# The first group norm in two parts, and shorter filling products ahead of the last stage

### What does this kernel compute?

```
x = x + conv(groupnorm(x))            # conv: 4x4 windows of shifted pixels, one 16x16 matrix
# triangle update; a = LN(groupnorm(x)), b_ = LN(z2), c = LN(z3), over 64 channels
z12, z13 = lin(a)*sigmoid(lin(a)), lin(a)*sigmoid(lin(a))
p2, p3   = lin(b_)*sigmoid(lin(b_)), lin(c)*sigmoid(lin(c))
z = einsum('bikc,bkjc->bijc', p2, z12) + einsum('bikc,bjkc->bjic', p3, z13)
z = elu(sigmoid(lin(a)) * lin(LN(z)))
x = x + z
```

### Which lines change?

The statistics of the first twelve chunks suffice for the norm of pair 1 (blocks 1 and 5, with their neighbours). Its means, variances and root are now computed between the statistics of chunks 12 and 13 and after; its products stand in TensorE's order after units 12 and 13 of p2. The mix begins with the four chunks of pair 1. The other pairs' norm follows: its products stand between slots 0 and 1 and between slots 2 and 3 of the mix, and its VectorE work ahead of the statistics of slot 0. The pieces of the z2 statistics move to later slots. The filling products go from 4 + 5 + 4 of 512 columns to 6 + 7 + 6 of 128 columns.

```diff
@@ -181,7 +181,7 @@
         cols = arena.take(2 * NNORM + 1)
         eps = arena.take(1)
         x_mv = arena.take(WB * 2)
-        gq = arena.take(8 * WB)
+        gq = arena.take(11 * WB)
         tuples = [arena.take(RUNS * 3) for _ in range(2)]
         spare = arena.take(192)
         std = [arena.take(RUNS) for _ in range(2)]
@@ -199,7 +199,7 @@
         X_B, X_A, X_Z, X_S = range(0, 8), range(8, 12), range(12, 14), range(14, 16)
         xr = ([B[:, n * CHUNK:(n + 1) * CHUNK] for n in range(8)] + [in_A(n) for n in range(4)]
               + [Z[:, n * CHUNK:(n + 1) * CHUNK] for n in range(2)] + [S[1], S[2]])
-        MIX_ORDER = [*X_S, *X_A, *X_Z, *X_B]
+        MIX_ORDER = [*X_B[4:], *X_S, *X_A, *X_Z, *X_B[:4]]
 
         s3 = [B[:, (QUADS - 1) * Q_SIZE + k * CHUNK:][:, 0:CHUNK] for k in range(2)]
 
@@ -273,14 +273,16 @@
         z_sums, sum_z, squares = ps[:, 0:2 * BANK], bank[0], bank[1]
         rstd_dve = bank[7][:, 0:HALF]
         out_bank = [bank[2 + k % OUT_BANKS] for k in range(STEPS)]
+        late_bank, early = 1, gq[:, 6 * WB:]
         NCONST = 16 * 8
 
         P_AMONG_X = [0, 1, 7]
 
-        MIX_WB = [3, 2, 0, 1]
+        MIX_WB = [1, 3, 2, 0]
+        EARLY_WB, EARLY_AFTER = MIX_WB[0], 3 * PER_WB - 1
 
         GN_STATS = CHUNKS_SET // 2
-        MIX_STATS = {GN_STATS + 1: 13, GN_STATS + 2: 22, GN_STATS + 3: MIXSLOTS - 1}
+        MIX_STATS = {GN_STATS + 1: 19, GN_STATS + 2: 25, GN_STATS + 3: MIXSLOTS - 1}
 
         BY_DVE = [UNITS_SET + e for e in (6, 7)]
         DVE_SCALES = [UNITS_SET + e for e in range(12, UNITS_SET, 3)]
@@ -559,12 +561,12 @@
                 def keep_clock(n, b):
 
                     for _ in range(n):
-                        pe.matmul(bank[b], ident, view(ident, 0, [[0, UNIT], [1, P]]), start=True, stop=True)
-
-                def group_mean(x, o, n):
+                        pe.matmul(bank[b][:, 0:P], ident, ident, start=True, stop=True)
+
+                def group_mean(x, o, n, b=small_bank):
 
                     pe.wait_ge(gn_in, n)
-                    o = bank[small_bank][:, o:o + WB]
+                    o = bank[b][:, o:o + WB]
                     g = [gmat[:, k * P:(k + 1) * P] for k in range(5)]
                     pe.matmul(o, g[0], x, start=True, stop=False)
                     pe.matmul(o[:, 0:1], g[1], x[:, 0:1], start=False, stop=False)
@@ -660,17 +662,28 @@
                     if u + 2 < UNITS_SET // 2:
                         turn(u + 2)
                     project(u)
-                group_mean(view(x_mv, 0, [[2, WB]]), 0, 1)
-                group_mean(gq[:, 0:WB], WB, 2)
-                pe.wait_ge(gn_in, 3)
-                pe.matmul(bank[small_bank][:, 2 * WB:3 * WB], fcw, gq[:, WB:2 * WB], start=True, stop=True).then_inc(gn_mm, 1)
+
+                    if u == 12:
+                        group_mean(view(x_mv, 0, [[2, WB]]), 0, 1)
+                    if u == 13:
+                        group_mean(early[:, 0:WB], WB, 2)
+
+                def group_shift(of, b, n):
+                    pe.wait_ge(gn_in, n)
+                    pe.matmul(bank[b][:, 2 * WB:3 * WB], fcw, of[:, WB:2 * WB], start=True, stop=True).then_inc(gn_mm, 1)
 
 
                 half = UNITS_SET // 2
                 pe.wait_ge(lin_r, half)
+                group_mean(view(x_mv, 0, [[2, WB]]), 0, 3, late_bank)
+                group_shift(early, small_bank, 4)
                 for m in range(MIXSLOTS):
                     k, part = MIX_ORDER[m // 2], m % 2
                     pe.wait_ge(mixw_r, MIX_WB.index(k // PER_WB) + 1)
+                    if m == 1:
+                        group_mean(gq[:, 0:WB], WB, 5, late_bank)
+                    if m == 3:
+                        group_shift(gq, late_bank, 6)
                     if m == 2:
 
                         pe.wait_ge(bias_r, 1)
@@ -690,9 +703,9 @@
                         pe.wait_ge(x1_r, MIXSLOTS - 1 + u - half)
                     project(u)
                     if u == half:
-                        group_mean(gq[:, 0:WB], 3 * WB, 4)
+                        group_mean(gq[:, 0:WB], 3 * WB, 7)
                     if u == half + 1:
-                        group_mean(gq[:, 0:WB], 4 * WB, 5)
+                        group_mean(gq[:, 0:WB], 4 * WB, 8)
 
                 for e in range(2, 8):
                     turn(UNITS_SET + e)
@@ -714,11 +727,11 @@
                 pe.wait_ge(gated, ALL_SLOTS)
                 triangle(B, channel_major, A, channel_major, z_2)
                 pe.wait_ge(z_2, NTRI)
-                keep_clock(4, small_bank)
+                keep_clock(6, small_bank)
                 pe.wait_ge(sq_r, NTRI)
-                keep_clock(5, small_bank)
+                keep_clock(7, small_bank)
                 pe.wait_ge(u_var, 1)
-                keep_clock(4, small_bank)
+                keep_clock(6, small_bank)
 
 
                 for k in range(STEPS + 2):
@@ -827,18 +840,20 @@
                         copy_turned(u + 2)
                     if u == 5:
                         root(3)
-                act.wait_ge(gn_var, 1)
-                act.activation(gq[:, 2 * WB:3 * WB], gq[:, 2 * WB:3 * WB], ACT.Sqrt).then_inc(gn_root, 1)
+                for n, of in enumerate((early, gq)):
+                    act.wait_ge(gn_var, n + 1)
+                    act.activation(of[:, 2 * WB:3 * WB], of[:, 2 * WB:3 * WB], ACT.Sqrt).then_inc(gn_root, 1)
                 root(GN_STATS)
 
-                act.wait_ge(bias_r, 1)
                 for m in range(MIXSLOTS):
                     k, part = MIX_ORDER[m // 2], m % 2
                     wb, h0 = k // PER_WB, k % PER_WB * MIX_H
                     to_cols, to_rows = xr[k][:, 0:CHUNK // 2], xr[k][:, CHUNK // 2:CHUNK]
                     act.wait_ge(m_bn, m + 1)
+                    of = early if wb == EARLY_WB else gq
+                    act.wait_ge(bias_r, 1 if wb == EARLY_WB else 2)
                     at = (2 + 2 * (m % 3)) * BANK
-                    bias = [gq[:, 3 * WB + w:3 * WB + w + 1] for w in (wb, wb + WB // 2)]
+                    bias = [of[:, 3 * WB + w:3 * WB + w + 1] for w in (wb, wb + WB // 2)]
                     act.activation(to_cols[:, part * BANK:(part + 1) * BANK], ps[:, at:at + BANK], ACT.Identity, bias=bias[0])
 
                     for b in range(2):
@@ -861,7 +876,7 @@
 
                 for u in range(half, UNITS_SET):
                     if u == half + 2:
-                        act.wait_ge(gn_var, 2)
+                        act.wait_ge(gn_var, 3)
                         act.activation(t_a, t_b, ACT.Sqrt).then_inc(gn_root, 1)
                     sigmoid(u)
                     copy_turned(u + 2)
@@ -1008,6 +1023,7 @@
 
 
                 dve.memset(eps, EPS).then_inc(eps_r, 1)
+                dve.memset(x_mv, 1.0)
                 p_stats(0)
                 dve.wait_ge(const_l, NCONST)
                 fcb = cols[:, 2 * NNORM:2 * NNORM + 1]
@@ -1039,6 +1055,36 @@
 
                 half = UNITS_SET // 2
                 gm, q = gq[:, 4 * WB:5 * WB], gq[:, 0:WB]
+                rs = gq[:, 2 * WB:3 * WB]
+                first = dict(of=early, b=small_bank, at=(0, 1))
+                second = dict(of=gq, b=late_bank, at=(2, 4))
+
+                def group_square(of, b, at):
+                    dve.wait_ge(gn_mm, at[0] + 1)
+                    gm, q = of[:, 4 * WB:5 * WB], of[:, 0:WB]
+                    link(dve.tensor_copy(gm, bank[b][:, 0:WB]))
+                    link(dve.tensor_tensor(q, view(x_mv, 0, [[2, WB]]), gm, ALU.subtract))
+                    link(dve.tensor_tensor(q, q, q, ALU.mult))
+                    dve.tensor_tensor(q, q, view(x_mv, 1, [[2, WB]]), ALU.add).then_inc(gn_in, 1)
+
+                def group_var(of, b, at):
+                    dve.wait_ge(gn_mm, at[1] + 1)
+                    dve.tensor_scalar(of[:, 2 * WB:3 * WB], bank[b][:, WB:2 * WB], EPS, None, ALU.add).then_inc(gn_var, 1)
+
+                def group_weights(of, n, pairs):
+                    dve.wait_ge(gn_root, n)
+                    rs = of[:, 2 * WB:3 * WB]
+                    link(dve.reciprocal(rs, rs))
+                    dve.tensor_tensor(of[:, WB:2 * WB], rs, of[:, 4 * WB:5 * WB], ALU.mult).then_inc(gn_in, 1)
+                    for pair in pairs:
+                        for wb in (pair, pair + WB // 2):
+                            ins = dve.scalar_tensor_tensor(mix_w[wb], fcw, rs[:, wb:wb + 1], ident, ALU.mult, ALU.add)
+                        ins.then_inc(mixw_r, 1)
+
+                def group_bias(of, b, n):
+                    dve.wait_ge(gn_mm, n)
+                    dve.tensor_scalar(of[:, 3 * WB:4 * WB], bank[b][:, 2 * WB:3 * WB], -1.0, fcb, ALU.mult, ALU.add).then_inc(bias_r, 1)
+
                 norm_after = {}
                 p_norm_of(0)
                 for k in range(NXCHUNK):
@@ -1056,31 +1102,23 @@
                         dve.wait_ge(x_bn, 4 * (k + 1))
                         for wb in (k // PER_WB, k // PER_WB + WB // 2):
```

(46 more changed lines are left out.)

### Where does the old version spend its time?

How to read it: one execution, slowest core, us unless ns; L and a number is a source line. 1 busy time by engine, 2 the same in 40 slices (tenths; PEclk the granted TensorE clock), 3 DMA queues, 4 the chain that set the end, 5 groups by cost and what they waited for, 6 DMA issues and landing times.

```text
span 478.3 us, 12276 instructions; the slowest of 8 cores (468.8 to 478.3 us)
## 1 busy us (share of the span) xinstructions
PE 407.2 (85%) x4778; PEld 311.0 (65%) x4778; DVE 375.2 (78%) x945; ACT 276.9 (58%) x574; POOL 279.8 (59%) x243
## 2 busy tenths in 40 slices
PE   0686666997988799899998999988979998998993
PEld 0265554332333688677786898777768788993893
DVE  2899998687999764787769991799949986897495
ACT  0145763464767566677786354766737673343595
POOL 0599792420624729999800480588938851982197
PEclk9999797897999579999999999999979999998997
DMA  7999991299998518566957700555345407407835
GB/s 216 331 340 342 343 310 70 88 228 358 289 314 290 193 34 318 176 201 206 298 167 250 264 31 1 179 178 172 132 145 177 145 39 172 97 1 204 235 133 219
DMA packets 48752, 94.28 MB, mean 197 GB/s; under 512 B 18740, under 2 KB 35510, under 8 KB 41016
## 3 DMA queue, kind: packets, MB, share of 16 engines
q1 hardware_dynamic: 27448, 72.54, 47.2%
q10 hardware_dynamic: 21248, 20.97, 13.6%
HBM read 68.34 MB, written 25.17 MB: 196 GB/s over the span
## 4 chain that ended last, share of the span: by engine, by line
PE 61%; DVE 10%; ACT 6%; issue 4%; DMA 3%; POOL 2%; ACTq 2%; POOLq 0%; DVEq 0%
PE ps L609 18%; PE ps L634 11%; PE ps L624 8%; DVE arena L935 6%; PE ps L681 6%; PE ps L592 5%; PE ps L582 5%; DMA arena<-x 3%; PE ps L562 3%; POOL arena L555 2%; ACT arena L845 2%; ACT arena L842 2%; ACTq L853 1%; PE ps L743 1%; DVE arena L1006 1%
## 5 line engine op out<-in xcount | busy, mean ns | idle before, releaser
L493 POOL TENSOR_TENSOR arena<-arena 128x512 f32<-128x512 f32 x126 | 153.3, 1234 | 153.2 <-DVE arena L953 76.8
L609 PE MATMUL ps<-arena 64*64 64x128 f32 (+1 forms) x2560 | 116.6, 287 | 7.4 <-issue 6.5
L609 PEld LDWEIGHTS ps<-arena 64*64 64x64 f32 (+1 forms) x2560 | 93.6, 151 | 19.9 <-issue 14.4
L781 ACT ACTIVATE arena<-ps 128x512 f32<-128x512 f32 x96 | 57.4, 598 | 57.4 <-PE ps L609 50.1
L1001 DVE TENSOR_TENSOR arena<-ps,arena 128x512 f32<-128x512 f32 x80 | 54.8, 686 | 37.6 <-ACT arena L781 36.2
L773 ACT ACTIVATE arena<-ps 128x512 f32<-128x512 f32 x128 | 75.9, 595 | 3.7 <-PE ps L582 2.2
L986 DVE TENSOR_TENSOR arena<-arena 128x512 f32<-128x512 f32 x73 | 71.7, 992 | 0.5 <-POOL arena L493 0.3
L681 PE MATMUL ps<-arena 128*128 128x512 f32 x128 | 64.6, 652 | 5.8 <-ACT arena L845 5.5
L935 DVE BATCH_NORM_STATS2 arena<-arena 128x6 f32<-128x128 f32 x256 | 53.6, 281 | 11.9 <-DMA arena<-z 11.9
L496 POOL TENSOR_TENSOR arena<-arena 128x512 f32<-128x512 f32 x55 | 59.6, 1084 | 4.3
L634 PE MATMUL ps<-arena 128*128 128x128 f32 x512 | 58.2, 276 | 2.6 <-DVE arena L1001 1.4
(11 more groups left out here) (123 smaller groups left out, 456.4 us busy)
## 6 DMA issues: line engine op xcount, KB each, us to landing
arena<-z SPq DMA_DIRECT2D x24, 1024.0 KB, 6.8
arena<-x SPq DMA_DIRECT2D x16, 1024.0 KB, 21.3
x_cols<-arena ACTq DMA_DIRECT2D x16, 512.0 KB, 4.3
x_rows<-arena ACTq DMA_DIRECT2D x16, 512.0 KB, 5.6
arena<-x_cols SPq DMA_DIRECT2D x8, 1024.0 KB, 6.1
arena<-x_rows SPq DMA_DIRECT2D x8, 1024.0 KB, 5.1
sg_d<-arena ACTq DMA_DIRECT2D x16, 256.0 KB, 4.7
arena<-x_cols SPq DMA_DIRECT2D x16, 256.0 KB, 6.7
```

Of the source, the lines that this page charges most:

```text
L493: pool.tensor_tensor(x, x, factor_ap(unit, shift_p, shift_3, shift_x), ALU.add).then_inc(shifted, 1)
L609: ins = pe.matmul(o, x, w, start=True, stop=True)
L781: act.activation(dst, src, ACT.Sigmoid).then_inc(sig, 1)
```

### How fast was the old version?

| | us |
|---|---|
| time, median of 3 runs | 479.42 (479.09 to 480.71) |
| the profiled execution | 480.09, span of its slowest core 478.3 |
| spans of the eight cores | 468.8 to 478.3 |
| VectorE busy, 75 to 84 us, then 84 to 89 us | 6.57 of 9, then 2.34 of 5 |
| granted TensorE clock in the same two stretches | 0.63, then 0.65 |
| the same, 89 to 112 us and 128 to 157 us | 0.99 and 0.98 |
| products of 128 columns (L634), from 417.80 us on | 108 records in 12.22 |

### What did the forecast say?

It took TensorE's own filling products as the bound ahead of the last stage and no gain at the first norm (+5 - 4 = +1): 479.4 - 6 + 1 = 474.4 us, 8 times in 10 between 470.5 and 477.8.

### Faster or slower?

Run time went up by 1.3%.

The changed kernel takes 485.75 us (median of 4 runs) against 479.25 us: ratio 1.0128, 95% interval 1.0091 to 1.0165. I had forecast 474.4 us, faster. One of the four runs, of 525.83 us, had all cores of one die at a granted clock near 0.80; it and the experiments' runs of that kind are in the medians but in no ratio.

What follows compares the result with a forecast made beforehand.

Steps and rivals of the forecast that it cites:

- The filling products: Ahead of the last stage: shorter products let the transposes start 4.3 to 6.5 us earlier, the end with them; -6 us.
- The step that failed: In the mix: z2 statistics pieces come later, so the 4.50 us wait for their load goes; -4 us.
- The rival that I named: Last stage at half clock, most of the 6 us lost; mix 5 us late, load still waited for: 481 us; slower, 0.05.
- The fear that short products leave the clock low: Last stage: TensorE too idle, clock at half level as it starts, eating most of the 6 us.
- The later start on the mix: First norm: VectorE's first statistics of the mix at 90 instead of 85.44; +5 us.
- the two waits that I named: First norm: VectorE waits some 2 us for the mean behind unit 12's products; later norm products wait behind slots 0 and 2.
- My sum: Whole kernel: 479.4 - 6 + 1 = 474.4 us, the +1 being +5 and -4.
- about 80: Start of the mix: its first product comes at about 80 us, earlier than 81.65.

### Why was the prediction wrong?

**The main cause.** The new order puts four chunks of pair 1 ahead of the chunks of x whose buffers three z2 chunks need (X_S and X_Z in the diff). Their x1 stores go out 8 slots later, the z2 loads behind those stores land after VectorE wants the data, and it waits, with the mix behind it. The kernel before with the new order alone (with its matrices and z2 pieces in step) took 488.09 us against 477.72, ratio 1.0227; VectorE's waits for z2 went from 4.6 to 10.6 us on the median core. The changed kernel with two chunks of pair 1 first instead of four had no such wait on any core and took 474.43 us, ratio 0.9962 instead of 1.0128. The norm in two parts with the short filling products, in the old order (and with the late part's products all ahead of slot 0), took 474.84 us, ratio 0.9934.

**The step that failed.** I had written that "the pieces of z2 statistics come later, and the wait of 4.50 us for their load goes: -4". I moved only the reader. The same line of the diff moves the writer as well: a load starts when the last store from its buffer has landed, and that store is issued when its slot is done. The pieces of the first of these z2 chunks moved 6 slots (from slots 10 to 13 to slots 16 to 19), the stores that free its buffer 8 slots. The last chunk's pieces stayed at slots 28 to 31 while its buffer's stores moved from slots 13 and 15 to slots 21 and 23: a load that had been in time (started at 129.60 on core 0) now started at 156.94 on core 5 and was waited for. So the term was +6 us of waits on the median core and not -4, and with the order alone the median core's span grew by 7.7 us. The slowest core, which is the one that counts, grew by 10.7; that excess is not in the waits for z2, as two cores that waited as long ended 5 us or more earlier, and its cause stays open. The gain of 4 us was there to be had in another order: with two chunks of pair 1 first, no core waited for z2 at all.

**The rival that I named.** It had a low clock in the last stage, a late mix and the load waited for "all the same". It had the late mix right and came nearer to the time (481 us), but not by its mechanism: the last stage gained its 5 to 6 us, and the load was waited for much longer than before, not as long.

**The filling products: right.** I had put 6 us on them. Alone they gave 473.53 us against 477.72, ratio 0.9892 (0.9856 to 0.9929), or 5.2 us. On the slowest cores the stretch from first filling product to first transpose went from 12.96 to 6.46 us, on the median core from 11.3 to 6.4; core 0, which I had read, was one of two of the eight with 12.9 us or more; the others had 11.2 or 11.3. The fear that short products leave the clock low did not come true: the granted clock from the first transposes on was 0.94 in the changed kernel (450 to 483 us) and 0.93 before (445 to 478 us), and that stretch took 33.4 us in both.

**The later start on the mix: right in time, too dear in price.** I said 90 us for VectorE's first statistics and +5 us. They came at 92.33 on core 5, through the two waits that I named: 1.89 us for the early mean and 4.28 us for the late part's second mean, whose products stand behind slot 0 of the mix. In the mix it cost 6 us: with the norm in two parts in the old order and short filling products, the median core's mix statistics end at 161.1 us, and at 155.1 with short filling products alone. But the whole kernel took only 0.4% (2 us) more, with intervals that overlap, as it was 3.8 us shorter between the first z12 product and the first filling product (227.2 and 231.0 us). My sum had no term for that. The mix's first product at "about 80" was 81.20; that it starts at all earlier is worth nothing, since VectorE, with the norm of the other pairs still to do, takes up slot 0's result only at 92.33.

**The sum.** By the runs' ratios, on 479.25 us: order +10.9 us, filling products -5.2, norm in two parts +2, together +7.7; measured +6.1 by the ratio and +6.5 by the medians. The ratios give 1.0227 x 0.9934 = 1.016 beside 1.0128 (1.0091 to 1.0165), so the three parts add up within what was measured.

**The length of the loads.** The loads that came late were not slower. In the changed kernel SyncE issued two z2 loads of 1 MB from 123.22 us on (core 5), and they took 10.2 and 12.8 us to land; in the kernel before the same two, issued from 101.16 us on (core 0), took 10.0 and 12.3. The third took 7.6 us in the changed kernel and 7.1 before. So they landed late because they started late. While x was loading, with nearly no stores, the core's DMA moved up to 346 GB/s, at which 2.1 MB would take 6.1 us, an estimate. These loads ran among ScalarE's stores: from 117 to 135 us the core moved 2.78 MB on the queue of the stores and 2.08 MB on that of the loads.

The Trainium skill, page "DMA: Bandwidth & Descriptors", section "Issuing engines are not separate DMA queues", says that copies started by different engines run on the same 16 DMA engines and interleave. The trace agrees with that: beside the stores the second of the two loads landed 12.8 us after its issue, where the estimate for both without stores is 6.1. No run here took the stores away to show that they are the cause.

### What carries over to other kernels?

When the order of a loop's pieces changes, follow every buffer that a piece gives back: list for each load the last store that frees its buffer, in which slot that store is issued, and in which slot the load is read; the distance between the two is what the order must keep. Moving the reader later hides nothing if the same line moves the release later by more. And time the filling work against what it waits for: filler that outlasts its reason is plain loss, here 5 us.

### What I had not expected of the hardware

Something behind the mix goes faster with the norm in two parts. From the first z12 product to the first filling product the median core takes 228.2 us in the changed kernel, 227.9 with two chunks of pair 1 first and 227.2 with the old order. The three kernels with the norm whole take 231.7 (the kernel before), 231.0 (short filling products alone) and 231.7 us (the order alone). The gain is not one of lateness: with the order alone the mix ends at 162.8 us, later than the 161.1 of the norm in two parts in the old order, and gets nothing back. Most of it lies in gaps of TensorE ahead of its products of L611 (L609 in the kernel before) in which the profile shows nothing that it waited for: from 260 to 432 us they come to 2.2 to 2.8 us on the median core of the three kernels with the norm in two parts, and to 5.3 to 5.9 us of the others. GpSimd also waits less for loads there (58 to 60 us against 65 to 66). What the norm in two parts does to these gaps was not tried and stays open.

The waits are also uneven. The eight cores run the same program, and their waits for z2 in the changed kernel lie between 6.5 and 14.4 us. Core 6, with the least, has the shortest span (472.6 us), and core 5, with the most, the longest (483.4 us). In the kernel before with the new order alone the two do not go together: one core waited 12.6 us and had a span of 478.8 us, another waited 12.1 and had 490.2. Why the cores differ was not tried either.
